# A two-layer decoder on eight cores: key values moved, roots earlier, another order within a step, fewer warming products

**Profiler page.** How to read it: one execution, slowest core, us unless ns; L and a number is a source line. 1 busy time by engine, 2 the same in 40 slices (tenths; PEclk the granted TensorE clock), 3 DMA queues, 4 the chain that set the end, 5 groups by cost and what they waited for, 6 DMA issues and landing times. The chain is left out here.

```text
span 361.5 us, 8953 instructions; the slowest of 8 cores (355.5 to 361.5 us)
## 1 busy us (share of the span) xinstructions
PE 301.0 (83%) x3026; PEld 140.9 (39%) x3026; DVE 223.2 (62%) x453; ACT 217.2 (60%) x358; POOL 79.6 (22%) x150
## 2 busy tenths in 40 slices
PE   7486988669988899988999899889998768788774
PEld 2224766424732233323334233324335324354342
DVE  0361875368788768787876987896216693327331
ACT  1058444256347776878785777878883462563744
POOL 5018315416400003000003052242001120113000
PEclk9759999899999999999999999999999985899997
DMA  6998222220122220000000000000000000000000
GB/s 149 278 324 276 67 78 107 105 102 10 40 86 105 106 105 21 2 3 2 0 2 3 2 2 2 2 3 2 1 2 2 1 2 1 0 2 4 2 1 29
DMA packets 6668, 18.32 MB, mean 51 GB/s; under 512 B 912, under 2 KB 2912, under 8 KB 6624
## 3 DMA queue, kind: packets, MB, share of 16 engines
q1 hardware_dynamic: 6128, 17.59, 14.7%
q10 hardware_dynamic: 496, 0.16, 0.2%
HBM read 15.84 MB, written 1.90 MB: 49 GB/s over the span
## 5 line engine op out<-in xcount | busy, mean ns | idle before, releaser
L1114 DVE TENSOR_REDUCE mpart<-banks 128x2 f32<-128x802 f32 x128 | 123.8, 991 | 27.1 <-PE banks L915 25.8
L1073 ACT ACTIVATE pT<-banks 128x1024 f32<-128x1024 f32 (+1 forms) x104 | 105.9, 1024 | 36.4 <-PE banks L928 35.1
L943 PE MATMUL acc<-pT,v 128*9 128x256 f32 (+1 forms) x832 | 64.4, 381 | 0.0
L915 PE MATMUL banks<-Kst,Qu 64*128 64x401 f16 x256 | 43.2, 336 | 9.4 <-ACT pT L1073 5.7
L928 PE MATMUL banks<-Qs,Kst 64*128 64x256 bf16 (+1 forms) x416 | 41.0, 274 | 3.3 <-DVE mpart L1114 2.4
L928 PEld LDWEIGHTS banks<-Qs,Kst 64*128 64x128 f16 (+1 forms) x416 | 12.9, 95 | 48.7 <-issue 48.7
L915 PEld LDWEIGHTS banks<-Kst,Qu 64*128 64x128 bf16 x256 | 14.1, 93 | 32.6 <-issue 29.1
L1711 DVE TENSOR_REDUCE c_nmax<-lring 128x2 f32<-128x256 f32 (+1 forms) x32 | 15.8, 549 | 7.9 <-PE lring L1416 7.7
L1167 POOL TENSOR_TENSOR accS<-accS,rinv 128x256 f32<-128x256 f32 x8 | 5.8, 726 | 67.6 <-ACT rinv L1057 67.6
L943 PEld LDWEIGHTS acc<-pT,v 128*9 128x9 f32 (+1 forms) x832 | 12.3, 88 | 21.4 <-issue 20.8
L483 DVE SCALAR_TENSOR_TENSOR vs<-pv,tscale,bvb 128x256 f32<-128x256 f32 x32 | 13.8, 475 | 9.0 <-PE pv L307 9.0
(11 more groups left out here) (326 smaller groups left out, 474.0 us busy)
## 6 DMA issues: line engine op xcount, KB each, us to landing
Kst<-kscr SPq DMA_DIRECT2D x32, 200.1 KB
xnat<-in_x_rows_dram SPq DMA_DIRECT2D x4, 512.0 KB, 13.1
xcols<-in_x_cols_dram SPq DMA_DIRECT2D x4, 512.0 KB, 14.2
ctxT<-in_ctx_cols_dram SPq DMA_DIRECT2D x2, 800.5 KB, 10.7
kscr<-khl SPq DMA_DIRECT2D x4, 400.2 KB
wt<-in_weights_dram SPq DMA_DIRECT2D x1, 576.0 KB, 15.6
cm<-in_const_mats_dram SPq DMA_DIRECT2D x1, 512.0 KB, 14.3
wp<-in_wp_dram SPq DMA_DIRECT2D x2, 256.0 KB, 10.3
```

The source lines that it names most:

```text
L915: ins = mm(out[:, o, 0:UCOL], Qu[b][64 * o:64 * o + 64, 2 * q + i, P * half:P * half + P], keys.Kst[b][64 * o:64 * o + 64, 2 * q + i, 400 ...
L943: ins = mm(acc[32 * i:32 * i + HD + 1, 0:L], keys.v9[b][0:r, kt, 4 * q + i, :], pT[s % PBUF][0:r, i % 2, L * (i // 2):L * (i // 2) + L], s ...
L1073: activation(pT[s % PBUF][0:r, :, :], two_banks("SCORES", s)[0:r, :, :], ACT.Exp).then_inc(exp_done, 1)
L1114: v.tensor_reduce(mpart[gr % 2][:, half, 2 * i:2 * i + 2, c], two_banks("PAIR", n)[:, :, 0:UCOL], AX.X, ALU.max)\
```

**Old kernel.**

| | us |
|---|---|
| time, median of 3 runs (range) | 360.75 (359.94 to 362.34) |
| the profiled execution's own time | 363.03 |
| span of its slowest core, core 3 | 361.5 |
| spans of the others | 355.5 to 359.5 |
| TensorE (PE) busy on core 3 | 301.0 |
| VectorE (DVE) busy | 223.2 |
| ScalarE (ACT) busy | 217.2 |
| GpSimd (POOL) busy | 79.6 |

**Reference program.**

```python
x = x + L0_attn(layernorm(x))             # gated Toeplitz mixing over the 16 rows, 8 heads
x = x + L0_xattn(layernorm(x), ctx_1024)  # 16 heads of 8 over 1601 context rows, q and k normed
x = x + L0_ffn(layernorm(x))              # fp4 quantised, gated
x = x + L1_attn(layernorm(x))             # linear recurrence over time
x = x + L1_xattn(ctx_1024, ctx_1024, layernorm(x))   # causal, 16 heads of 8
x = x + L1_ffn(layernorm(x))              # three products, tanh

# L0_xattn_ref
q = (x_query @ Wq).reshape(B, Nq, H, D).transpose(0, 2, 1, 3)
kv = (x_context @ Wkv).reshape(B, Nc, 2, H, D)
k = kv[:, :, 0].transpose(0, 2, 1, 3)
v = kv[:, :, 1].transpose(0, 2, 1, 3)
q = layernorm(q, ln_g, ln_b)
k = layernorm(k, ln_g, ln_b)
attn = softmax(einsum('bhqd,bhkd->bhqk', q * SCALE, k))
out = einsum('bhqk,bhkd->bhqd', attn, v)
```

**Change tried.** In `stage_first` the four value pieces leave their place ahead of the projections. Pieces 0 and 1 go around the last convolution and the output product; pieces 2 and 3 go into step -1 of `stage_cross`. Four warming products stand before the last key variance and four behind it; the three at the stage's end go. The roots of the layer norm stand behind the second key piece on ScalarE. The Toeplitz blocks are made in two operations instead of eight, and the table of logarithm and exponential is loaded later. In `stage_cross` all pairs of a step stand ahead of its values and scores, each pair of the steps before `WARM` has one warming product fewer, six are added ahead of the first query transposition and of the first query stack, the last head group is normalised by VectorE instead of GpSimd with its output two steps earlier, and the stacks of the second layer's first query go to the last stage.

```diff
-                def keep_warm(products):
-
-                    for k in range(products):
-                        nc.tensor.matmul(pv[:, 0, k % 2, :], xcols[:, k, :], wvc[:, :], start=True, stop=True)
-
                 def convolve(n):
                     if n == 0:
-                        pe.wait_ge(toep_in, CONV_HEADS)
+                        pe.wait_ge(toep_in, B)
...
+                    if n == 3:
+                        warm(WARM_LAST)
                     need(pe, keys.krs_ln, n)
                     keys.variance(pe, n, pk[:, 1, :])
...
-                pe.wait_ge(keys.krs_ln, 4)
-                for n in range(4):
-                    need(pe, keys.v9_in, n - 1)
-                    keys.values(pe, n, pk[:, n % 2, :])
+                warm(WARM_LAST)
...
                 pe.wait_ge(rest_in, 16)
-                pe.wait_ge(keys.v9_in, 4)
+                pe.wait_ge(keys.krs_ln, 4)
                 nc.tensor.matmul(pk[:, 0, 0:P], wt[:, F2, :], wt[:, F3, :], start=True, stop=True).then_inc(prod, 1)
+                keys.values(pe, 0, pk[:, 1, :])
                 convolve(NV - 1)
                 pe.wait_ge(fold, 1)
-                nc.tensor.matmul(pk[:, 1, 0:P], wt[:, F1, :], w23[:, :], start=True, stop=True).then_inc(prod, 1)
+                nc.tensor.matmul(pk[:, 0, 0:P], wt[:, F1, :], w23[:, :], start=True, stop=True).then_inc(prod, 1)
-                keep_warm(3)
...
                 ins.then_inc(out_mm, 1)
+                pe.wait_ge(keys.v9_in, 1)
+                keys.values(pe, 1, pk[:, 1, :])
...
                     if n == 1:
                         act.wait_ge(prod, 3)
                         nc.scalar.copy(g.wqc[:, :], pu[:, 1, D1:D1 + P]).then_inc(prod_in, 1)
-
-                act.wait_ge(small, 3)
-                nc.scalar.activation(ln1[:, :], var[:, :], ACT.Ln, bias=g.eps[:, 0:1]).then_inc(roots, 1)
...
+                        act.wait_ge(small, 3)
+                        nc.scalar.activation(ln1[:, :], var[:, :], ACT.Ln, bias=g.eps[:, 0:1]).then_inc(roots, 1)
...
                 act.preload_act_table(ACT.Silu)
-                for n in range(4):
-                    keys.take_values(act, nc.scalar.copy, n, pk[:, n % 2, :])
...
-                act.preload_act_table_set(LN_EXP)
                 act.wait_ge(prod, 4)
                 nc.scalar.copy(w23[:, :], pk[:, 0, 0:P]).then_inc(fold, 1)
+                keys.take_values(act, nc.scalar.copy, 0, pk[:, 1, :])
                 act.wait_ge(prod, 5)
-                nc.scalar.copy(g.w123[:, :], pk[:, 1, 0:P]).then_inc(prod_in, 1)
+                nc.scalar.copy(g.w123[:, :], pk[:, 0, 0:P]).then_inc(prod_in, 1)
+                act.preload_act_table_set(LN_EXP)
+                keys.take_values(act, nc.scalar.copy, 1, pk[:, 1, :])
...
-                for h in range(CONV_HEADS):
...
+                for n in range(B):
+                    v.tensor_tensor(toep[:, :, 8 * n:8 * n + 8], rsb[:, n, :].unsqueeze(2).broadcast_to([P, CONV_HEADS, 8]),
...
-    for kind, n in (("CENTRE", 0), ("QMM", 0), ("QVAR", 0), ("KEY", 4), ("QNAT", 0), ("VAR", 4), ("STACK", 0), ("KEY", 5)):
+    for kind, n in (("CENTRE", 0), ("QMM", 0), ("QVAR", 0), ("KEY", 4), ("VAL", 2), ("QNAT", 0), ("VAR", 4), ("VAL", 3), ("STACK", 0),
+                    ("KEY", 5)):
...
-            add(after_scores(gr, 5), "OUT", gr // 4)
+            add(after_scores(gr, 5 if gr < GROUPS - 1 else 3), "OUT", gr // 4)
...
-          + at_steps(query_items(0), [TAIL + 12, TAIL + 14, TAIL + 16, TAIL + 18, TAIL + 18]))
+          + at_steps(query_items(0)[0:3], [TAIL + 12, TAIL + 14, TAIL + 16]))
...
-            return pairs[0:1] + values + scores + pairs[1:] + side.get(step, [])
+            return pairs + values + scores + side.get(step, [])
...
                             if step < WARM:
-                                keep_warm(acc[:, L:2 * L], (3 if step in side else 5) + (step >= 9))
+                                keep_warm(acc[:, L:2 * L], (2 if step in side else 4) + (step >= 9))
...
-                            if (kind, n) in (("DEN", GROUPS - 1), ("QSTACKA", 0)):
+                            if (kind, n) in (("QNAT", 0), ("STACK", 0)):
+                                keep_warm(acc[:, L:2 * L], 6)
+                            if (kind, n) in (("DEN", GROUPS - 1), ("QNATC", 0)):
                                 keep_warm(bank(kind, n)[:, 0:L], 5)
...
+                    elif kind == "DEN" and n == GROUPS - 1:
+                        dve.wait_ge(rinv_in, n + 1)
+                        v.tensor_tensor(accS[:, n % 4, :], accS[:, n % 4, :], rinv[:, :], ALU.mult).then_inc(out_norm, 1)
...
-    out = tokens[0:1] + [("CVAL", 1)] + tops(0) + tokens[1:3]
+    out = tokens[0:1] + query_items(0)[3:] + [("CVAL", 1)] + tops(0) + tokens[1:3]
```

More of the change, by code:

```diff
@@ L216, in stage_first @@
         GROUP, VSB, LAGV = 8, 4, 4
+        WARM_LAST = 4
         NG = VT // GROUP
@@ L410, in _ @@
                         nc.scalar.copy(g.wqc[:, :], pu[:, 1, D1:D1 + P]).then_inc(prod_in, 1)
-                act.wait_ge(small, 3)
-                nc.scalar.activation(ln1[:, :], var[:, :], ACT.Ln, bias=g.eps[:, 0:1]).then_inc(roots, 1)
[L414 to L417, removed]
+                        act.wait_ge(small, 3)
+                        nc.scalar.activation(ln1[:, :], var[:, :], ACT.Ln, bias=g.eps[:, 0:1]).then_inc(roots, 1)
+                        nc.scalar.activation(ln2[:, :], var[:, :], ACT.Ln, bias=g.eps[:, 1:2]).then_inc(roots, 1)
+                        act.wait_ge(roots, 2)
+                        nc.scalar.activation(rstd[:, :], ln1[:, :], ACT.Exp, scale=-0.5).then_inc(roots, 1)
+                        nc.scalar.activation(sd[:, :], ln2[:, :], ACT.Exp, scale=0.5).then_inc(roots, 1)
                 act.wait_ge(zeroed, 1)
                 act.preload_act_table(ACT.Silu)
-                for n in range(4):
-                    keys.take_values(act, nc.scalar.copy, n, pk[:, n % 2, :])
                 for n in range(NV):
@@ L463, in _ @@
                 delta = g.cv[:, V_DELTA:V_DELTA + 8]
-                for h in range(CONV_HEADS):
-                    v.tensor_tensor(toep[:, h, :].rearrange("p (n b) -> p n b", b=8),
-                                    rsb[:, :, h:h + 1].broadcast_to([P, B, 8]),
-                                    delta.unsqueeze(1).broadcast_to([P, B, 8]), ALU.mult).then_inc(toep_in, 1)
+                for n in range(B):
+                    v.tensor_tensor(toep[:, :, 8 * n:8 * n + 8], rsb[:, n, :].unsqueeze(2).broadcast_to([P, CONV_HEADS, 8]),
+                                    delta.unsqueeze(1).broadcast_to([P, CONV_HEADS, 8]), ALU.mult).then_inc(toep_in, 1)
                 dve.wait_ge(roots, 4)
@@ L1164, in _ @@
                             other_parts(pool, nc.gpsimd, n)
-                        elif kind == "DEN":
+                        elif kind == "DEN" and n < GROUPS - 1:
                             pool.wait_ge(rinv_in, n + 1)
```

**Predicted.** TensorE was taken to wait on a chain in the first stage and to set the pace in the first key group. 3 + 2 + 2 - 0.3, less some absorbed, made 6 us: 354.5 us, range 350 to 359.

**Outcome.** New time over old: 0.9847, so faster.

The changed kernel takes 355.47 us (median of 4 runs, 354.19 to 356.44) against 360.82 us before. The ratio is 0.9847, 95% interval 0.9808 to 0.9886: 5.4 us, 1.5%. The profiled execution took 356.44 us, and its slowest core 354.9 us instead of 361.5 us.

The account below looks back on a forecast made before the run.

Parts of the forecast that it names:

- Values out of the way: First stage: without key values ahead, projections start once the last key variance is out, less the roots' delay; 3 us won.
- the roots' cost: First stage: roots standing earlier on ScalarE push the first projection back by about their own length, four times 0.31 us.
- The stage's end: First stage's end: three warming products taking 2.58 us go, two value pieces come in; net about 2 us won.
- Fewer warming products: First key group, where TensorE sets the pace: one product fewer on some 20 pairs at 0.11 us gives back 2 us.
- The prediction's way to the other side: First key group: fewer warming products lower the clock, losing about 10 us, 364.5 us; slower by over 1% given 0.06.
- Query chain: Query chain: value pieces and warming products put in fill waits and may cost 0.3 us.
- Order within a step: Cross stage: pairs standing ahead of scores, counted as nothing.
- The tail: Kernel's end: the earlier last output against query stacks moved into the last stage, counted as nothing.

**Why the prediction came out as it did.**

The time, 355.47 us for 354.5 predicted, was right, and so was the direction; the division of the 5.4 us was not. That the total came so near is partly luck: the values and the warming products were counted too high, while the order within a step was counted as nothing and the clock's gain in the query chain (the query and key work ahead of the first pair) was not foreseen. The prediction's terms, 3, 2 and 2 us won and 0.3 lost, add to 6.7 us, of which it let some be absorbed.

**The main cause of the gain, as far as the runs show it, is the cross stage, to which the prediction gave 2 of those 6.7 us.** With the old order within a step and one more warming product per pair put back, the kernel took 358.4 us, ratio 0.9926 against 0.9847 with the whole change: 2.9 us. With the key values put back ahead of the projections it took 357.8 us, 1.7 us; with the early table load and the three warming products at the first stage's end put back 357.0 us, 0.9 us; with the roots put back 357.0 us, 0.2 us. Of these four only the first is clear of the changed kernel's interval (0.9898 to 0.9954 against 0.9808 to 0.9886). They add to 5.7 us against 5.5 by the ratio of the whole, but with intervals this wide that is no proof that the rest of the change gives nothing; the rest was not run by itself.

- **Values out of the way: 3 us predicted.** The mechanism was right: their copies waited for a table load, and without them the first projection starts 14.3 us behind the first key product instead of 18.4 us. The median core gained 3.9 us up to the last convolution (46.40 to 42.52), but the slowest core gained nothing there. What was mis-sized is the roots' cost, taken as four times 0.31 us. Roots in front of the last key pieces make those wait for the row statistics, which differ by core. Where the statistics ended 6 to 8 us behind the first key product, the stage up to the last convolution took 42.1 to 42.5 us instead of 45.2 to 46.8; one core, at 8.6 us, took 44.4; where they ended 12.6 and 13.3 us behind, 46.2 and 47.3 us. The second of these was the slowest core of the profiled execution. Before the change three cores had their statistics as late (12.5 to 12.7 us) and took no longer than the others (45.2 to 46.5 us), since the roots stood behind the key pieces.
- **The stage's end: 2 us net predicted.** The stretch from last convolution to the cross stage fell by 2.2 us, from 7.86 to 5.67. The step that failed is its reason, that the three warming products cost 2.6 us. Before the change the output projection started 3.51 us behind the last convolution, and 1.06 us after; with the products alone put back it was 1.55 us, with the early table load as well 1.69, so together they cost 0.6 us. About 1.1 us had been the clock: six of eight cores were partly at its lower level there (1.2 instead of 2.4 GHz, a mean of 0.71 to 0.81 of full clock) and took 3.36 to 3.84 us, the two at full clock 2.44 and 2.45. The remaining 0.75 us fits the value piece that now stands ahead of the last convolution, beside which the table can load; that is read from the order of the lines. Why the clock now stays at its upper level there is open. It did so on all eight cores with the load and the products put back, and on seven of eight with the value pieces put back ahead of the projections, so it needs neither the absence of the one nor the presence of the other.
- **Fewer warming products: 2 us predicted, 1.3 measured.** The prediction took the removed work, 20 times 0.11 us, for time. TensorE's busy time in the stretch from first pair to first score did fall by 1.8 us (23.01 to 21.20), but 0.5 us of it became waiting. The prediction's way to the other side, a fall of the clock in this stretch, did not happen: it stayed at 1.00. Its price of 10 us was also too low by its own figures, as 25 us of work at 0.43 us a record instead of 0.24 would lose about 20.
- **Query chain: 0.3 us lost predicted, 0.5 us won** (10.40 to 9.87). The loss was forecast well and the clock was left out. On the two cores whose clock had been 1.00 over the chain's first 6 us it took 9.42 us before, and 9.80 to 9.97 us on the eight cores now, so the added work costs 0.4 to 0.5 us. On the other six the clock had been 0.72. With the value pieces put back ahead of the projections, and the twelve warming products still in the chain, it was 0.72 on all eight, from the chain's first products on, so the piece just ahead of the chain may matter more than the two inside it; that was not run. The Trainium skill, "TensorE: Matmul & The Clock Gate", section "What's actually happening", says that the clock follows how busy TensorE has recently been; the trace agrees, with a granted clock of 0.72 in the query chain without the value pieces and 1.00 with them. It is no guarantee: in the profiles of five more kernels, each with something else put back and the value pieces kept there, 6 of 40 cores were at 0.72.
- **Order within a step: nothing predicted, 1.7 us measured.** This is the step that the prediction left out, as large as what putting the values back costs. TensorE is the busy engine there (150 of 164 us), and in the changed kernel it is idle for 14.0 us of that stretch instead of 15.1 with the old order (164.37 - 150.39 and 166.09 - 151.04); the other 0.6 us is busy time. Its named waits fall from about 13.5 to 12 us: 0.9 us of that where the stacks of the groups' queries wait for GpSimd (1.3 to 0.4 us), the rest as pairs wait less than scores wait more. Why the pairs wait less is left open, as the order also decides which output bank of TensorE each step gets.
- **The tail: nothing predicted.** The stretch from the last exponential to the last stage fell by 1.2 us (7.02 to 5.82), with the last group's output earlier, its normalisation on VectorE and the query stacks gone; in the last stage, where those stacks now stand, 1.1 us of it came back (9.61 to 10.75 on cores whose clock held). Five cores lost another 1.1 us to a lower clock there. None of this was run by itself; the causes are read from the order of the lines.

**What to carry to other kernels.**

Real work that must be done somewhere can be better filler for a busy engine's waits than warming products, and its place can go with another clock in what follows: the query chain ran at 1.00 with the value pieces in and ahead of it, at 0.72 with twelve warming products alone. Before an operation is moved forward in an engine's order, look on every core when its input comes: the new place makes everything behind it wait for the latest one, and the slowest core sets the time. In a stage where one engine is over 90% busy, try the order of issue within a step before counting it as nothing.

**What was not expected of the hardware.**

VectorE's operations over 36 columns took 0.18 to 0.22 us alone and 1.03 to 1.30 us while GpSimd worked on tiles of 512 columns beside them, so that the statistics' chain on core 4 (22.28 to 27.59 us) took 5.3 us instead of 1.4 us on core 0 (20.63 to 22.05 us). Each of the four long ones ended 0.03 to 0.08 us behind the end of a GpSimd operation. Before the change three cores had such chains too (4.3 to 5.1 us), where the roots still stood behind the key pieces. The Trainium skill, "SBUF — State Buffer", section "Who interferes with whom", says that the two engines share one port pair and that the later one waits for the whole instruction of the other; the trace agrees, with 1.16 to 1.27 us for the GpSimd operations beside them.
